# Attention's side jobs in another order, statistics in halves, and other opening loads

## What was changed

The jobs of a round have another order: k, q, v and wo in even slots, transposes and logits in odd ones, the logits in two halves and the second of them one round later. The statistics of a tile are taken two sequences at a time in separate slots, and gathered in another. GpSimd's normalisations and v splits, and the stores of x2 and its normalised form, move to other slots. In the opening x is loaded first, then the weights of k, the first y and the weights of q; each weight has its own semaphore, waits move to the first use, and the clearing of kb (96 partitions, no longer 128) comes behind the first normalisation.

```diff
-LT, LE, LP, LO = 2, 3, 4, 5
+LT, LE, LP, LO = 2, 3, 4, 6
...
-        JOBS = ((0, "xnT", 0, 0), (1, "xnT", 0, 1), (2, "k", 0, 0), (3, "k", 0, 1), (4, "q", 0, 0), (5, "q", 0, 1),
-                (6, "oT", -2, 0), (7, "oT", -2, 1), (8, "v", 0, 0), (9, "wo", -2, 0), (10, "wo", -2, 1), (11, "v", 0, 1),
-                (12, "xlnT", -3, 0), (13, "xlnT", -3, 1), (15, "lg", -3, 0))
-        jobs = [(r, s, kind, r + of, i) for r in range(G + 3) for s, kind, of, i in JOBS if 0 <= r + of < G]
+
+        JOBS = ((0, "k", 0, 0), (1, "xnT", 0, 0), (2, "k", 0, 1), (3, "xnT", 0, 1), (4, "q", 0, 0), (5, "lg", -4, 1),
+                (6, "q", 0, 1), (7, "oT", -2, 0), (8, "v", 0, 0), (9, "oT", -2, 1), (10, "v", 0, 1), (11, "xlnT", -3, 0),
+                (12, "wo", -2, 0), (13, "xlnT", -3, 1), (14, "wo", -2, 1), (15, "lg", -3, 0))
+        jobs = [(r, s, kind, r + of, i) for r in range(G + 4) for s, kind, of, i in JOBS if 0 <= r + of < G]
...
-            return (sem, g + 1) if kind == "lg" else (sem, g * 2 + i + 1)
+            return sem, g * 2 + i + 1
...
-            for name in WN:
-                sp.dma_start(w[name][:], a[f"w{name}T"].rearrange("(c p) n -> p c n", p=P)).then_inc(w_loaded, 16)
-            sp.dma_start(gateT[:], a["gateT"].rearrange("(c p) n -> p c n", p=P)).then_inc(const_loaded, 16)
+            def load_w(name):
+                sp.dma_start(w[name][:], a[f"w{name}T"].rearrange("(c p) n -> p c n", p=P)).then_inc(w_loaded[name], 16)
+
+
+            sp.dma_start(x_in[:], x_v[0]).then_inc(x_loaded, 16)
+            load_w("k")
+            sp.dma_start(yT[:, 0], y_v[0]).then_inc(y_loaded[0], 16)
+            load_w("q")
             with nc.allow_non_contiguous_dma(reason="bias columns, once"):
                 sp.dma_start(bqk[:, 0, :], a["bq"].rearrange("(c p) -> p c", p=P)).then_inc(const_loaded, 16)
                 sp.dma_start(bqk[:, 1, :], a["bk"].rearrange("(c p) -> p c", p=P)).then_inc(const_loaded, 16)
                 sp.dma_start(bvT[:], a["bv"].rearrange("(c p) -> p c", p=P)).then_inc(const_loaded, 16)
             sp.dma_start(bo[:], a["bo"].partition_broadcast(P)).then_inc(const_loaded, 16)
+            sp.dma_start(gateT[:], a["gateT"].rearrange("(c p) n -> p c n", p=P)).then_inc(const_loaded, 16)
+            load_w("v")
+            load_w("o")
...
+                else:
+                    sp.wait_ge(cleared, half + 1)
...
-                for name, at, tile, split, stored in (("k", 4, kx, k_split, k_stored), ("q", 6, qx, q_split, q_stored)):
-                    if s in (at, at + 1) and 0 <= r < G:
-                        i = s - at
+                for name, at, tile, split, stored in (("k", 2, kx, k_split, k_stored), ("q", 6, qx, q_split, q_stored)):
+                    if s in (at, at + 2) and 0 <= r < G:
+                        i = (s - at) // 2
...
-                if s == 12 and 0 <= r - 2 < G:
-                    sp.wait_ge(x2_ready, (r - 1) * 2)
-                    sp.dma_start(x2_v[r - 2], x2[:]).then_inc(x2_stored, 16)
-                if s == 3 and 0 <= r - 3 < G:
+                if s == 2 and 0 <= r - 3 < G:
+                    sp.wait_ge(x2_ready, (r - 2) * 2)
+                    sp.dma_start(x2_v[r - 3], x2[:]).then_inc(x2_stored, 16)
+                if s == 7 and 0 <= r - 3 < G:
                     sp.wait_ge(xln_ready, (r - 2) * GB)
                     sp.dma_start(xln_v[r - 3], xln[:]).then_inc(xln_stored, 16)
...
-            for i in range(2):
-                nc.gpsimd.memset(kb[i][:].bitcast(F32), 0.0)
...
-            pool.wait_ge(bias_ready, 1)
...
+                if s == 1 and 0 <= r - 3 < G:
+                    if r > 3:
+                        pool.wait_ge(xln_stored, (r - 3) * 16)
+                        pool.wait_ge(xlnT_full, (r - 3) * 2)
+                    normalise(x2, xln, 1, r - 3, stats2_ready, rstd2_link, xln_ready)
...
-                if s == 7 and 0 <= r + 1 < G:
+                if s == 10 and 0 <= r + 1 < G:
                     if r >= 0:
                         pool.wait_ge(xnT_full, (r + 1) * 2)
                     normalise(x_in, xn, 0, r + 1, stats_ready, rstd_link, xn_ready)
-                if s in (10, 13) and 0 <= r < G:
-                    i = (s - 10) // 3
+                    if r == -1:
+                        for half in range(2):
+                            nc.gpsimd.memset(kb[half][0:ROWS].bitcast(F32), 0.0).then_inc(cleared, 1)
+                if s in (9, 12) and 0 <= r < G:
+                    i = (s - 9) // 3
...
-                if s == 14 and 0 <= r - 2 < G:
-                    if r > 2:
-                        pool.wait_ge(xln_stored, (r - 2) * 16)
-                        pool.wait_ge(xlnT_full, (r - 2) * 2)
-                    normalise(x2, xln, 1, r - 2, stats2_ready, rstd2_link, xln_ready)
...
-            pe.wait_ge(w_ready, 1)
-            pe.wait_ge(w_loaded, 64)
-            pe.wait_ge(const_loaded, 80)
...
+                    if g == 0:
+                        pe.wait_ge(w_loaded["k"], 16)
...
-                    for b in range(GB):
+                    for b in range(2):
+                        t = slice((2 * i + b) * S, (2 * i + b + 1) * S)
                         for ch in range(DC):
-                            end = nc.tensor.matmul(out[:, b * E:(b + 1) * E], xlnT[:, ch, b * S:(b + 1) * S], gateT[:, ch, :],
+                            end = nc.tensor.matmul(out[:, b * E:(b + 1) * E], xlnT[:, ch, t], gateT[:, ch, :],
                                                    start=(ch == 0), stop=(ch == DC - 1))
...
-            def norm(tile, i, link, ready):
-                chain = Chain(dve, stats_link, link * GB)
-                for b in range(GB):
-                    chain.mark(nc.vector.bn_stats(stats[:, i, b, :], tile[:, b, :]))
-                chain.settle()
+            def stats_of(tile, i, half):
+                for b in (2 * half, 2 * half + 1):
+                    nc.vector.bn_stats(stats[:, i, b, :], tile[:, b, :]).then_inc(stats_link, 1)
+
+            def mean_var(i, link, ready):
+                dve.wait_ge(stats_link, (link + 1) * GB)
                 nc.vector.tensor_copy(after[:, 2 + i:3 + i], stats[:, i, 0, 0:1])
                 for b in range(GB):
                     end = nc.vector.bn_aggr(mv[:, i, b, :], stats[:, i, b, :])
                 end.then_inc(ready, 1)
 
-            norms = []
+
+            norm_at = {}
             for r in range(-1, G + 3):
                 if 0 <= r + 1 < G:
-                    norms.append((0, r + 1))
+                    norm_at[0, r + 1] = len(norm_at)
                 if 0 <= r - 2 < G:
-                    norms.append((1, r - 2))
-            norm_at = {what: k for k, what in enumerate(norms)}
+                    norm_at[1, r - 2] = len(norm_at)
...
+                    dve.wait_ge(x2_ready, g * 2 + i + 1)
+                    stats_of(x2, 1, i)
                     if i:
-                        dve.wait_ge(x2_ready, (g + 1) * 2)
-                        norm(x2, 1, norm_at[1, g], stats2_ready)
+                        mean_var(1, norm_at[1, g], stats2_ready)
...
-                if s == 5 and 0 <= r + 1 < G:
+                if s in (6, 8) and 0 <= r + 1 < G:
                     dve.wait_ge(x_loaded, (r + 2) * 16)
+                    stats_of(x_in, 0, (s - 6) // 2)
+                if s == 9 and 0 <= r + 1 < G:
                     if r >= 0:
                         dve.wait_ge(xn_ready, (r + 1) * GB)
-                    norm(x_in, 0, norm_at[0, r + 1], stats_ready)
-                if s == 2 and r - 4 in (3, 7, 11, 15):
+                    mean_var(0, norm_at[0, r + 1], stats_ready)
+                    if r == -1:
+                        dve.wait_ge(const_loaded, 80)
+                        nc.vector.tensor_scalar(bo[:], bo[:], c["tg"][:, 0:1], None, ALU.mult)
+                        nc.vector.tensor_scalar(bqk[:, 0, :], bqk[:, 0, :], -0.25, None, ALU.mult).then_inc(bias_ready, 1)
+                        dve.wait_ge(bias_ready, 1)
+                if s == 8 and r - 4 in (3, 7, 11, 15):
                     softmax((r - 4) // 4)
-                if s == 4 and r - 4 in (3, 7, 11, 15):
+                if s == 11 and r - 4 in (3, 7, 11, 15):
```

More of the change, by code:

```diff
@@ L201, in attention @@
         m_ps = [r_.ps(f"m_ps{i}", [P, 512], F32) for i in range(2)]
-        w_loaded, const_loaded, w_ready, bias_ready, fixed = (
-            r_.sem(n) for n in ("w_loaded", "const_loaded", "w_ready", "bias_ready", "fixed"))
+        const_loaded, w_ready, bias_ready, fixed, cleared = (
+            r_.sem(n) for n in ("const_loaded", "w_ready", "bias_ready", "fixed", "cleared"))
+        w_loaded = {n: r_.sem(f"w{n}_loaded") for n in WN}
         x_loaded, mask_loaded, xres_loaded = (r_.sem(n) for n in ("x_loaded", "mask_loaded", "xres_loaded"))
@@ L291, in step @@
                 if s == 0:
-                    if 0 <= r + 1 < G:
-                        if r >= 0:
-                            sp.wait_ge(xn_ready, (r + 1) * GB)
```

(51 more changed lines are left out.)

## What the kernel has to compute

```python
def attention_part(x, y, mask):
    xn = layernorm(x)
    q, k, v = (t @ W.T + b for t, W, b in ((xn, Wq, bq), (y, Wk, bk), (y, Wv, bv)))   # split in 16 heads
    score = einsum('bqhd,bkhd->bhqk', q, k) / 4 + (1 - mask) * -1e9
    out = einsum('bhqk,bkhd->bqhd', softmax(score), v) @ Wo.T + bo
    return x + tanh(g_xattn) * out
def gate_part(x2):
    return softmax(layernorm(x2) @ gate_w.T)     # then top 32 rows per expert, silu(x Wg) * (x Wu) @ Wd, added back
```

## Where the time went without the edit

| what | value |
|---|---|
| median of 3 runs | 1947.2 us (1947.08 to 1949.45) |
| the profiled execution, and its span | 1946.38 us, 1944.7 us |
| busy share of the span: TensorE, VectorE, ScalarE, GpSimd | 91%, 76%, 54%, 32% |
| mean granted TensorE clock | 0.955 |
| exponential of one head (L517), x1024 | 393 ns |
| mask and maximum of one head (L595), x1024 | 286 ns |
| low half of the probabilities (L604), x256 | 690 ns |
| scores, one product of two heads (L417), x512 | 386 ns |

### One profiled run, no edit

The page is one execution under the profiler, slowest core; times in us unless marked ns, Lnnn a source line. Parts: engine busy times, 40 slices in busy tenths (PEclk is TensorE's granted clock), DMA queues, the critical chain, the costliest instruction groups (busy, mean ns, idle before and its releaser), DMA issues.

```text
span 1944.7 us, 36469 instructions
## 1 busy us (share of the span) xinstructions
PE 1770.5 (91%) x11912; PEld 1521.8 (78%) x11912; DVE 1475.4 (76%) x4543; ACT 1052.9 (54%) x2216; POOL 627.0 (32%) x773
## 2 busy tenths in 40 slices
PE   2889999999999844999999999999999999999994
PEld 1667777777777733888888888888888888888883
DVE  1899999999999843877766888767878767787654
ACT  1888888888888823444434445434444434443323
POOL 5366665666565422211201222102122101110000
PEclk9999999998999866999999999999999999999996
DMA  5988888888787334444534547435456345464405
GB/s 162 242 247 224 244 230 238 226 241 224 223 245 200 90 123 153 147 141 136 190 109 157 190 162 228 146 114 193 168 171 233 109 145 175 135 212 135 141 23 189
DMA packets 237290, 343.31 MB, mean 177 GB/s; under 512 B 16816, under 2 KB 181808, under 8 KB 235056
## 3 DMA queue, kind: packets, MB, share of 16 engines
q1 hardware_dynamic: 237104, 340.99, 57.0%
HBM read 231.88 MB, written 109.05 MB: 175 GB/s over the span
## 4 chain that ended last, share of the span: by engine, by line
PE 59%; DMA 1%; SPq 1%; POOL 1%; DVE 1%; ACT 0%; issue 0%; DVEq 0%; ACTq 0%
PE e_y L957 6%; PE e_y L956 6%; PE e_y L955 6%; PE e_g L938 6%; PE e_g L939 6%; PE e_g L940 6%; PE e_u L938 6%; PE e_u L940 6%; PE e_u L939 6%; PE e_beside L975 2%; PE e_beside L997 2%; POOL e_xlo L1130 1%; SPq L878 0%; PE e_beside L982 0%; DMA y<-e_cy 0%
## 5 line engine op out<-in xcount | busy, mean ns | idle before, releaser
L1103 ACT ACTIVATE e_hh<-e_g 128x512 f32<-128x512 f32 x256 | 153.1, 598 | 534.5 <-PE e_g L940 534.2
L1280 DVE TENSOR_TENSOR e_hh<-e_u,e_hh 128x512 f32<-128x512 f32 x256 | 176.9, 691 | 285.8 <-PE e_u L940 285.1
L517 ACT ACTIVATE a_prob<-a_negs,a_negmax 128x128 f32<-128x128 f32 x1024 | 326.1, 393 | 74.4 <-DVE a_negmax L595 73.0
L1124 POOL TENSOR_TENSOR e_xr<-e_xf,e_xr 128x256 fp32r<-128x256 f32 x128 | 110.8, 894 | 644.3 <-ACT e_xr L1026 644.3
L956 PE MATMUL e_y<-e_wlo,e_hhi 128*128 128x256 f32 x1024 | 289.7, 283 | 0.0
L957 PE MATMUL e_y<-e_whi,e_hlo 128*128 128x256 f32 x1024 | 289.5, 283 | 0.0
L955 PE MATMUL e_y<-e_whi,e_hhi 128*128 128x256 f32 x1024 | 288.7, 282 | 0.6 <-DVE e_hlo L1286 0.6
L1194 DVE TENSOR_TENSOR e_wlo<-e_stage,e_whi 128x1024 fp32r<-128x1024 f32 x192 | 244.4, 1274 | 4.9 <-ACT e_whi L1020 4.8
L595 DVE CUSTOM_DVE_ANT_0 a_negs<-a_score,a_far 128x128 f32<-128x128 f32 x1024 | 234.6, 286 | 0.3 <-issue 0.3
L1020 ACT ACTIVATE e_whi<-e_stage 128x1024 fp32r<-128x1024 f32 x192 | 202.0, 1053 | 38.9 <-DMA e_stage<-wu 38.9
L938 PE MATMUL e_g<-e_xr,e_whi 128*128 128x512 f32 x512 | 205.0, 400 | 10.9 <-POOL e_xr L1124 10.9
(11 more groups left out here) (139 smaller groups left out, 3643.9 us busy)
## 6 DMA issues: line engine op xcount, KB each, us to landing
e_stage<-wg SPq DMA_DIRECT2D x64, 512.0 KB, 6.3
e_stage<-wu SPq DMA_DIRECT2D x64, 512.0 KB, 5.3
e_stage<-wd SPq DMA_DIRECT2D x64, 512.0 KB, 5.2
k_scratch<-a_kx SPq DMA_DIRECT2D x96, 256.0 KB, 3.3
q_scratch<-a_qx SPq DMA_DIRECT2D x96, 256.0 KB, 3.2
a_qs<-q_scratch SPq DMA_DIRECT2D x64, 384.0 KB, 4.9
a_kb<-k_scratch SPq DMA_DIRECT2D x128, 192.0 KB, 5.2
rows_in<-e_gx SPq DMA_DIRECT2D x16, 1024.0 KB, 3.8
```

Of the source, the lines that this page charges most:

```text
L517: end = nc.scalar.activation(prob[:, u % 4, h, :], negs[:, u % 2, h, :], ACT.Exp, scale=-1.0, bias=negmax[:, u % 2, h:h + 1])
L1280: nc.vector.tensor_tensor(hh[:, t % 2, :], u_ps[t % 2][:], hh[:, t % 2, :], ALU.mult).then_inc(hh_ready, 1)
```

## A guess before measuring

VectorE (93.7 of 100 us busy) and TensorE (93.0) had little room, the loss lying in how their slots meet. From 1947 us, 15 us for attention and 9 us for the opening came off: 1923 us, range 1909 to 1938.

## On the chip

The kernel now needs 1.7% less time.

The changed kernel takes 1916.06 us (1914.53 to 1916.74, 4 runs) against 1947.46 us of the kernel before on the same chip: ratio 0.983, 95% interval 0.982 to 0.985. The profiled execution has a span of 1914.2 us, 30.5 us less than before.

What follows compares the result with a forecast made beforehand.

Steps and rivals of the forecast that it cites:

- the two main terms: Steady attention, 15 us less from VectorE's shorter waits, and the opening, 9 us less from scores starting earlier.
- The new order puts a split or a piece of statistics in every odd slot but one: VectorE's odd slots in attention: five had only scores and subtraction; all but one get a 0.72 us split or statistics.
- About two thirds of the 20.5 us, less what TensorE then demands: Attention: VectorE's waits for ScalarE's high half shrink, less TensorE's demands; about 10 us per 400, 15 us over 635.
- The opening: scores near 42, 9 us less: Before the first score: x issued earlier and kb cleared later let scores start near 42 instead of 51.46 us.
- The drain: 0.7 us gained and perhaps as much lost on GpSimd: End of attention: 0.7 us of statistics saved, perhaps lost again as GpSimd's normalisation stands before the last division.
- The strongest way to slower: Late q stores delay the slot 9 spread load, 3 us in 15 rounds: 45 us, 1968 us; slower by over 0.2%: 0.05.

## Looking back

### Why the prediction was right, and where its reasoning was off

The forecast was 1923 us with a range of 1909 to 1938; measured were 1916.06 us. The direction and the two main terms held; the size was low, 24 us forecast against 31 measured.

**The main cause of the measured outcome is that VectorE's side work was spread over the round: the odd slots in which it had only the scores fell from five to one.** With the new opening in place, the new order of jobs alone (statistics still whole, in slots 5 and 15) brought the kernel from 1941.5 to 1925.9 us and left two empty slots. Taking the statistics in halves, as the change does, brought it to 1916.1 us and left one. The new order is not needed for this. The old kernel with its old opening and old order, whose statistics alone were moved into four of its five empty slots (a placement that the change does not use), went from 1949.8 to 1921.1 us, and the round of 16 slots from 39.3 to 37.5 us. The mechanism is the one that was read from the waits. In a slot without side work VectorE gets ahead. In the next slot it reaches the low half of the probabilities before ScalarE has written the high half, and waits, 0.24 to 0.69 us in the round shown. That the waits cost time because the crowded slots cannot make it up is argued from the rounds, not shown by itself. The count of these waits between 200 and 600 us follows the count of empty slots: 53 (5.2 a round) for five empty slots before, 18 (1.7) for two with the new order and the old statistics, 11 and 12 (1.0 and 1.1) for one in the changed kernel and with the statistics moved alone, and 60 (6) for six when the outputs were pushed into the loaded slots.

**"The new order puts a split or a piece of statistics in every odd slot but one."** Right, and it counts two things as one. The order of jobs (new opening, statistics whole in old manner) gave 1925.9 us against 1941.5 without it: 15.6 us. The halves of the change gave a further 9.9 us; most of them stand in slots that had side work already, and the one piece in an empty slot is the mean and variance of x. The old order, with the new opening and the statistics in its empty slots, gave 1915.5 us: 26 us less than 1941.5, with no new order at all. Both ways fill the same empty slots, and the new order on top of filled slots shows no gain in the time: the changed kernel took 1916.1 us. Its round is 0.6 us longer than that of the old order with filled slots, and it gets back 1.9 us in the opening (scores at 42.8 against 44.7 us). Part of the longer round may be the new wait of TensorE, 12.6 us in 400, before the first q product: it is the same 12.6 us with the new order and whole statistics, and absent in every kernel of the old order. No run took it away alone.

**"About two thirds of the 20.5 us, less what TensorE then demands": 15 us forecast, 22.0 us measured between the first and the last score.** This is the term that was mis-sized. Three quarters of the wait went (20.5 to 5.2 us in 400), and TensorE's demands needed no subtraction: with the statistics moved alone TensorE still waited 11.7 us in 400 for the scores' buffer and the round was shorter than in the changed kernel. VectorE's idle time in 400 us, 25.9 us before, was 13.0 us after and 10.8 us with the statistics moved alone; its work per round is 36.5 to 36.8 us in each of these (39.3 x 0.935, 37.8 x 0.967, 37.5 x 0.973), so what shortened the round is its idle time, 12.9 us less in 400 where the forecast had 10. The Trainium skill, "Perfetto Trace Analysis", section "Identifying the Most-Contended Engine", says that for VectorE occupancy is a fair measure of the distance from its limit. This trace agrees: the busy share rose from 93.7% to 97.0% as the round fell from 39.3 to 37.8 us. The forecast had no term for the clock, which fell to half in some ten spells before and in none between 100 and 600 us after; estimated from the rounds with and without them, that is some 5 of the 22 us. It is not the main cause: the kernel with the statistics moved alone kept a spell in most rounds (clock 0.96) and was 28.7 us faster.

**The opening: scores near 42, 9 us less.** Right. They started at 42.81 us, 8.65 earlier, and the stations came near what was worked out: statistics 8.83 (8.7 forecast), first transpose 17.19 (17), last q split 27.57 (26). The forecast did not say that part of it hangs on the new order: with the new loads alone the scores started 6.5 us earlier, and the kernel took 1941.5 us, ratio 0.996, about 8 us less.

**The drain: 0.7 us gained and perhaps as much lost on GpSimd.** It lost 2.0 us. The place was named rightly and the size was not; the 0.7 us of gain was not measured by itself. The timeline of GpSimd after:

```profile
649.30 4.84 POOL L357 TENSOR_SCALAR a_xln<-a_x,a_mv,a_rstd 128x256 f32<-128x256 f32 x4
654.10 0.77 POOL L366 TENSOR_TENSOR a_on<-a_osum,a_rinv 128x128 f32<-128x128 f32 x2
```

The last two divisions stand behind 4.84 us of normalisation and start at 654.10, while VectorE had their sums at 650.7. Before, the last division followed its sum within 0.1 us.

**The strongest way to slower, q stored a slot later and its spread load late for the next group's scores,** did not come. Between 200 and 600 us no wait of TensorE for those loads is among its waits, and the rounds of the changed kernel are 37.8 us, one like the other, save for those with a softmax (38.75).

What stays open: why four long products in a row cost 0.6 us a round in the changed kernel (1928.6 us) and nothing visible in the old order with the statistics moved (37.2 us a round, also four in a row). The two differ in where the statistics stand (beside outputs and wo, or in empty odd slots), and no run changed that alone; the changed kernel with its statistics in its own empty slots was not built. Whether halves matter, or only the slots, was not tried either.

### What to carry to other kernels

Where one engine is over 90% busy and hands work back and forth with others once a slot, list its work slot by slot: the short waits behind its empty slots were most of the reserve here (20.5 of 25.9 idle us in 400), and their number a round can be counted in the trace. Moving an optional piece of work from crowded slots to empty ones was the smallest edit that reached it, and the largest gain of a single edit (28.7 us). When two edits fill the same empty slots, time them apart before keeping both: here the old order with its empty slots filled and the new opening was as fast as the whole change (ratios 0.981 and 0.983, intervals overlapping). The opening was separate, and its gain came through nearly whole (scores 6.5 us earlier, span 6.1 us shorter).

### What the runs showed of the hardware that was not expected

The granted clock fell for 3.4 us at a time in a TensorE that was over 90% busy by the records (92.99 of 100 us, and all of the 3.4 us in the spell shown). Most falls stood behind slots of transposes and small products with short waits between them, two behind transposes of the outputs and a wait of about 2 us. A short spell cost only 0.25 to 0.3 us of a round (39.13 against 39.38; with the statistics moved alone, 37.21 against 37.5). That this is so because VectorE sets the pace is argued and not shown. A spell of 6.8 us cost more: 38.6 against 37.2 us in the old order with the new opening and the statistics moved. The falls do not follow the program strictly. The same order of jobs and of statistics had a spell in most rounds in one execution and none between 160 and 565 us in another, whose new opening started its scores 8.7 us earlier.
